# P.V in runs of 16 units over two shared PSUM banks, and a prologue without GpSimd arithmetic

**Trace summary.** How to read it: one execution, slowest core, us unless ns; L and a number is a source line. 1 busy time by engine, 2 the same in 40 slices (tenths; PEclk the granted TensorE clock), 3 DMA queues, 4 the chain that set the end, 5 groups by cost and what they waited for, 6 DMA issues and landing times.

```text
span 5227.7 us, 103925 instructions; the slowest of 8 cores (5219.0 to 5227.7 us)
## 1 busy us (share of the span) xinstructions
PE 4741.5 (91%) x33728; PEld 1762.3 (34%) x33728; DVE 2373.4 (45%) x3102; ACT 4539.2 (87%) x4692; POOL 692.8 (13%) x615
## 2 busy tenths in 40 slices
PE   5556999999999999999999999999999999998888
PEld 2222333333333333333333333333333333332222
DVE  6995665566556653333323333333333333332223
ACT  3336999999999999999999999999999999999986
POOL 6772222122211110000000000000000000000000
PEclk8778999999999999999999999999999999999999
DMA  6655423532443233222223222222223222223213
GB/s 177 179 169 156 108 76 103 145 89 76 124 109 108 75 104 96 86 84 61 67 71 93 72 65 69 85 78 73 63 66 105 59 61 69 59 87 121 93 69 114
DMA packets 149430, 491.52 MB, mean 94 GB/s; under 512 B 23776, under 2 KB 40544, under 8 KB 132096
## 3 DMA queue, kind: packets, MB, share of 16 engines
q1 hardware_dynamic: 125616, 392.96, 24.6%
q0 software_dynamic: 23312, 91.91, 6.5%
HBM read 419.90 MB, written 113.12 MB: 102 GB/s over the span
## 4 chain that ended last, share of the span: by engine, by line
PE 74%; ACT 12%; DVE 7%; issue 5%; DMA 1%; DVEq 0%; ACTq 0%; SPq 0%; POOL 0%; POOLq 0%
PE psc L827 19%; PE ppv L843 14%; PE pf L881 14%; ACT ring L1032 12%; PE pf L857 9%; PE pf L890 7%; PE pf L758 5%; PE pf L773 3%; PE pf L898 2%; DVE ph L1175 2%; DVE ring L1166 1%; DVE pvs L1161 1%; DVE ph L1133 1%; PE psc L830 1%; DVE ph L1130 0%
## 5 line engine op out<-in xcount | busy, mean ns | idle before, releaser
L1032 ACT ACTIVATE ring<-psc,cbias 128x1024 bf16<-128x1024 f32 x4096 | 4229.5, 1146 | 387.5 <-PE psc L830 386.9
L827 PE MATMUL psc<-qb,kb 64*128 64x512 bf16 x4096 | 1381.1, 383 | 198.5 <-ACT ring L1032 193.4
L830 PE MATMUL psc<-qb,kb 64*128 64x512 bf16 x4096 | 1400.8, 387 | 0.0
L843 PE MATMUL ppv<-ring,vb 128*64 128x512 bf16 x4096 | 1133.7, 389 | 1.5 <-DVE pvs L1279 1.2
L845 PE MATMUL ppv<-ring,vb 128*64 128x512 bf16 x4096 | 1134.3, 389 | 0.0
L827 PEld LDWEIGHTS psc<-qb,kb 64*128 64x128 bf16 x4096 | 315.5, 93 | 1313.0 <-issue 1311.6
L881 PE MATMUL pf<-ph 128*128 128x512 bf16 x3072 | 724.7, 378 | 16.8 <-issue 9.9
L843 PEld LDWEIGHTS ppv<-ring,vb 128*64 128x64 bf16 x4096 | 348.2, 109 | 618.1 <-issue 465.7
L857 PE MATMUL pf<-ring,onesz 128*32 128x512 bf16 x8192 | 498.3, 385 | 12.4 <-DVE ph L1213 3.8
L881 PEld LDWEIGHTS pf<-ph 128*128 128x128 bf16 x3072 | 270.6, 97 | 401.0 <-issue 128.1
L1272 DVE TENSOR_TENSOR zacc<-pf,zacc 128x512 f32<-128x512 f32 x192 | 132.8, 692 | 540.8 <-PE pf L857 540.8
(11 more groups left out here) (108 smaller groups left out, 3934.5 us busy)
## 6 DMA issues: line engine op xcount, KB each, us to landing
ph<-xn_scr SPq DMA_DIRECT2D x63, 1024.0 KB, 5.8
ph<-wg_bf SPq DMA_DIRECT2D x192, 256.0 KB, 2.6
ph<-wu_bf SPq DMA_DIRECT2D x192, 256.0 KB, 2.6
ph<-wd_bf SPq DMA_DIRECT2D x64, 768.0 KB, 4.4
ph<-cs_t SPq DMA_DIRECT2D x71, 512.0 KB, 7.8
ring<-x_t SPq DMA_DIRECT2D x16, 2048.0 KB, 13.7
xn_scr<-ph SPq DMA_DIRECT2D x16, 1024.0 KB, 6.1
kb<-kt_scr SPq DMA_DIRECT2D x128, 128.0 KB, 3.7
```

The costliest lines, as they stand in the source:

```text
L827: te.matmul(sbank(b), kb[0:64, c * 128:(c + 1) * 128], qb[0:64, qt * TT:(qt + 1) * TT], start=True, stop=True, tile_position=(0, 0))
L830: te.matmul(sbank(b + 1), kb[64:128, c * 128:(c + 1) * 128], qb[64:128, qt * TT:(qt + 1) * TT], start=True, stop=True, tile_position=(64, ...
L843: te.matmul(ppv[0:64, :], vb[:, c * 128:c * 128 + 64], pr[:, 0:512], start=c == 0, stop=c == NCH - 1, tile_position=(0, 0))
L1032: sc.activation(out=slot(g), in_=psc[:, 512 * b:512 * b + 1024], func=AF.Exp, bias=cbias[:, 0:1], scale=1.0).then_inc(a_exp, 1)
```

**Timings so far.**

- time, median of 2 runs: 5307.18 us (5227.53 to 5386.83)
- profiled execution, its own time: 5229.26 us
- span of its slowest core (core 7), of all cores: 5227.7 us, 5219.0 to 5227.7 us
- busy: TensorE, ScalarE, VectorE, GpSimd: 91%, 87%, 45%, 13%
- chain that ended last, by engine: PE 74%, ACT 12%, DVE 7%, issue 5%
- largest group: exponentials on ScalarE, 4096 of 1146 ns: 4229.5 us busy, 387.5 us idle before them

**Task.**

```python
xn = _layernorm(x, axis=-1)
# attention on xn
qkv = jnp.einsum('bnc,cd->bnd', x, w_qkv).reshape(B, N, 3, NUM_HEADS, HEAD_DIM)
q = _rmsnorm(q, q_scale)
k = _rmsnorm(k, k_scale)
q, k = _apply_rope(q, k)
q = q.astype(jnp.float32) * HEAD_DIM ** (-0.5)
logits = jnp.einsum('bqhd,bkhd->bhqk', q, k)
attn = jax.nn.softmax(logits, axis=-1)
out = jnp.einsum('bhqk,bkhd->bqhd', attn, v).reshape(B, N, C)
s = jnp.einsum('bnc,cd->bnd', out, w_proj) + b_proj
# feed-forward on xn, integer weights times 1/127
gate = jnp.einsum('bsd,hd->bsh', x, wg)
up = jnp.einsum('bsd,hd->bsh', x, wu)
h = jax.nn.silu(gate) * up
g = _silu(jnp.einsum('bsh,dh->bsd', h, wd))
x = x + s * g
```

**Change tried.** P.V of a block's 16 units is issued in three runs of 6, 5 and 5 units, in iterations 0, 2 and 4 of a period of 8, as one accumulation group in bank `pf0`; VectorE adds its result to an accumulator in SBUF once a block (before: one copy every fourth block). `zsum` comes in iteration 5, fillers in 1, 3, 6 and 7. Fillers use either bank (`pf0` in iteration 6, else `pf1`), and each waits for the event before it in its own bank only. Gate and up groups alternate in pairs, so tanh and its product run once for two of them, on 1024 columns. In the prologue GpSimd's cast, its 3 of 8 chunks of the LayerNorm and its squares go: ScalarE casts x and squares K and Q from PSUM, VectorE takes all 8 chunks. In the loop GpSimd still squares K and Q. Rope and RMS steps on VectorE are placed in smaller pieces, and the room for them is worked out from the evictions of each iteration. The diff, cut:

```diff
@@ -48,7 +47,12 @@
         eng.wait_ge(self.sem, self.n)
 
 
+SLOT = (1, 3, 6, 7)
+PVS = {0: (0, 6), 2: (6, 11), 4: (11, 16)}
...
@@ -105,37 +109,45 @@
         sl += [None, None, None]
         for ft in range(NTO):
             n0 = NHC * ft
-            for n in range(3):
-                sl.append(("g", n0 + n))
-            for n in range(NHC):
-                sl.append(("u", n0 + n))
-                if n + 3 < NHC:
-                    sl.append(("g", n0 + n + 3))
+            sl += [("g", n0), ("g", n0 + 1)]
+            for n in range(0, NHC, 2):
+                if n + 2 < NHC:
+                    sl += [("g", n0 + n + 2), ("g", n0 + n + 3)]
+                sl += [("u", n0 + n), ("u", n0 + n + 1)]
             for m in range(NC * ft, NC * (ft + 1)):
                 sl += [("d", m, 0), ("d", m, 1), ("d", m, 2)]
+
+        self.slot_at = [2, 3] + [8 * v + 4 + r for v in range(NB) for r in SLOT]
+        self.slot_at = [i for i in self.slot_at if i < NI + 2]
         for qt in range(NQT - 1):
-            first = 4 * (4 * ((NPAIR - 1) * NQT + qt + 1) + 2)
+            first = self.slot_at.index(8 * (4 * ((NPAIR - 1) * NQT + qt + 1) + 1) + 4 + SLOT[0])
             while len(sl) < first:
                 sl.append(None)
             sl += [("o", qt, oo) for oo in range(NC)]
-        while len(sl) < 4 * NB:
-            sl.append(None)
-        assert len(sl) == 4 * NB, len(sl)
+        assert len(sl) <= len(self.slot_at), len(sl)
+        self.at = {s: self.slot_at[k] for k, s in enumerate(sl) if s is not None}
...
+        last = [0, 0]
+        for i in range(NI + 2):
+            v, j = divmod(i - 4, 8)
+            s = self.group_at.get(i)
+            if j == 4 and v >= 0:
+                s = ("pv", v)
+            elif j == 5 and v >= 0:
+                s = ("z", v)
+            if s is None:
+                continue
+            b = 0 if j in (4, 6) else 1
+            self.event[s] = len(self.event)
+            self.bank[s] = b
+            self.before[s] = last[b]
+            last[b] = len(self.event)
         self.last_of_load = {}
-        for k, s in enumerate(self.slots):
+        for s in self.slots:
             if s is None:
...
-            def cast(t):
-                gp.wait_ge(s_xf[t % 3], 16 * (t // 3 + 1))
-                if t:
-                    gp.wait_ge(p_s1, t)
-                gp.tensor_copy(out=xb[:, :, :], in_=xf[t % 3][:, :, :]).then_inc(q_xb, 1)
+            def squares(j, f):
+                gp.wait_ge(v_f, ev(("h", j, f)))
+                if j - 2 >= NPJ:
+                    gp.wait_ge(p_f, ev(("b", j - 2)))
+                else:
+                    gp.wait_ge(p_b, min(j - 1, NPJ))
+                gp.tensor_tensor(out=sq[j % 2][f][:, :], in0=raw[j % 2][f][:, :],
+                                 in1=raw[j % 2][f][:, :], op=ALU.mult).then_inc(q_sq, 1)
 
             load_w(0)
-            cast(0)
-            for u in range(NT + 1):
-                if u < NT:
-                    if u + 1 < NT:
-                        cast(u + 1)
-                    n = NC - NDL
-                    xt = xf[u % 3]
-                    gp.wait_ge(a_rstd, u + 1)
-                    gp.wait_ge(a_xsq, u + 1)
-                    tick.up(gp.tensor_tensor(
-                        out=xt[:, NDL:NC, :], in0=xt[:, NDL:NC, :],
-                        in1=rstd[:, :].unsqueeze(1).to_broadcast([128, n, TT]), op=ALU.mult))
-                    tick.hold(gp)
-                    gp.wait_ge(v_b, u + 1)
-                    if u >= 2:
-                        gp.wait_ge(p_v, 2 * (u - 1))
-                        gp.wait_ge(p_h, 2 * (plan.pre_jobs[u - 2][-1] + 1))
-                        gp.wait_ge(g_xn[u % 2], 16 * (u // 2))
-                    gp.tensor_tensor(
-                        out=xp[u % 2][:, NDL:NC, :], in0=xt[:, NDL:NC, :],
-                        in1=brow[:, :].unsqueeze(1).to_broadcast([128, n, TT]), op=ALU.subtract
-                        ).then_inc(q_ln, 1)
-                if u >= 1:
-                    for j in plan.pre_jobs[u - 1]:
-                        for f in range(2):
-                            gp.wait_ge(a_raw, 2 * j + f + 1)
-                            if j >= 2:
-                                gp.wait_ge(p_b, j - 1)
...
-                te.wait_ge(q_sq, 2 * (j + 1))
+                if j < NPJ:
+                    te.wait_ge(a_sq, 2 * (j + 1))
+                else:
+                    te.wait_ge(q_sq, 2 * (j + 1 - NPJ))
                 te.matmul(out, bones[:, :], sq[j % 2][0][:, :], start=True, stop=False)
                 te.matmul(out, bones[:, :], sq[j % 2][1][:, :], start=False, stop=True
...
@@ -834,43 +804,45 @@
             def pv(g):
                 Q, c = divmod(g, NCH)
                 P, qt = divmod(Q, NQT)
-                if c == 0 and Q:
-                    te.wait_ge(v_pv, Q)
-                if qt == 0 and c % 16 == 0:
-                    te.wait_ge(s_v[c // 16], 16 * (P + 1))
+                first, last = g % 16 == 0, g % 16 == 15
+                if first:
+                    te.wait_ge(v_f, plan.before[("pv", g // 16)])
+                    if qt == 0:
+                        te.wait_ge(s_v[c // 16], 16 * (P + 1))
                 te.wait_ge(a_exp, g + 1)
                 pr = slot(g)
-                te.matmul(ppv[0:64, :], vb[:, c * 128:c * 128 + 64], pr[:, 0:512],
-                          start=c == 0, stop=c == NCH - 1, tile_position=(0, 0))
-                te.matmul(ppv[64:128, :], vb[:, c * 128 + 64:(c + 1) * 128], pr[:, 512:1024],
-                          start=c == 0, stop=c == NCH - 1, tile_position=(0, 64)
-                          ).then_inc(p_pv, 1)
-
-            def zsum(blk):
-
-                te.wait_ge(v_f, plan.event[("z", blk)])
-                te.wait_ge(a_exp, 16 * blk + 16)
+                te.matmul(pf[0][0:64, :], vb[:, c * 128:c * 128 + 64], pr[:, 0:512],
+                          start=first, stop=last, tile_position=(0, 0))
+                i = te.matmul(pf[0][64:128, :], vb[:, c * 128 + 64:(c + 1) * 128],
+                              pr[:, 512:1024], start=first, stop=last, tile_position=(0, 64))
+                if last:
+                    i.then_inc(p_f, 1)
+
+            def zsum(v):
+
+                te.wait_ge(v_f, plan.before[("z", v)])
                 for k in range(8):
-                    pr = [slot(16 * blk + 2 * k), slot(16 * blk + 2 * k + 1)]
+                    pr = [slot(16 * v + 2 * k), slot(16 * v + 2 * k + 1)]
                     for q in range(4):
                         hh, odd = divmod(q, 2)
-                        i = te.matmul(pf[32 * q:32 * (q + 1), :], onesz[:, :],
+                        i = te.matmul(pf[1][32 * q:32 * (q + 1), :], onesz[:, :],
                                       pr[odd][:, 512 * hh:512 * (hh + 1)], start=k == 0,
                                       stop=k == 7, tile_position=(0, 32 * q))
                 i.then_inc(p_f, 1)
 
             def group(s):
-                te.wait_ge(v_f, plan.event[s])
+                te.wait_ge(v_f, plan.before[s])
...
-                if j == 0 and blk:
-                    pv(16 * blk - 4)
-                    pv(16 * blk - 3)
-                    zsum(blk - 1)
-                elif j == 1 and blk:
-                    pv(16 * blk - 2)
-                    pv(16 * blk - 1)
-                elif j in (2, 4, 6) and blk < NB:
-                    for k in range(4):
-                        pv(16 * blk + 2 * j - 4 + k)
-                if j % 2 and blk < NB and plan.slots[4 * blk + j // 2] is not None:
-                    group(plan.slots[4 * blk + j // 2])
+                v, j = divmod(i - 4, 8)
+                if j in PVS and v >= 0:
+                    for k in range(*PVS[j]):
+                        pv(16 * v + k)
+                elif j == 5 and v >= 0:
+                    zsum(v)
+                elif i in plan.group_at:
+                    group(plan.group_at[i])
 
 
             qt = NQT - 1
-            outs = [sbank(k) for k in range(6)] + [pf[:, :], ppv[:, :]]
...
@@ -953,13 +920,20 @@
             sc.preload_act_table_set("natural_log_exp_and_others")
             sc.wait_ge(v_con, 1)
 
+            def cast(t):
+                sc.wait_ge(s_xf[t % 3], 16 * (t // 3 + 1))
+                if t:
+                    sc.wait_ge(p_s1, t)
+                sc.activation(out=xb[:, :, :], in_=xf[t % 3][:, :, :], func=AF.Copy
+                              ).then_inc(a_xb, 1)
+
             def square(t):
-                sc.wait_ge(s_xf[t % 3], 16 * (t // 3 + 1))
                 if t:
                     sc.wait_ge(p_s2, t)
                 sc.activation(out=xsq[:, :, :], in_=xf[t % 3][:, :, :], func=AF.Square
                               ).then_inc(a_xsq, 1)
 
+            cast(0)
             square(0)
             for u in range(NT + 2):
                 if u < NT:
@@ -972,13 +946,14 @@
                         sc.wait_ge(a_rstd, u)
```

(143 more changed lines are left out.)

204 lines of the change are left out of this document (92 added, 112 removed).

**Forecast.** VectorE was taken to bound the prologue and TensorE the loop: 5229 - 88 (prologue) - 130 (loop) = 5011 us, with a little added for an unseen collision, 5030 us; range 4930 to 5160 us.

**Effect.** Change in run time: -7.2%.

The changed kernel takes 0.928 of the time before (95% interval 0.925 to 0.931): about 4850 us where the kernel before takes 5227 us. The profiled execution took 4850.87 us, its slowest core (core 4) 4848.2 us.

What follows compares the result with a forecast made beforehand.

Steps and rivals of the forecast that it cites:

- The prologue is bound by VectorE, and GpSimd's large passes hold up its short products: Prologue, 24 us a tile: without GpSimd's passes two 512-column products lose about 6.1 us, smaller ones some 1.5 us.
- 18.5 us a tile, 88 us in all: Prologue: 16 us of VectorE work a tile, 18.5 us taken with ScalarE's work partly ahead; 16 x 5.5 = 88 us saved.
- The loop gains 2.7%, 130 us: Loop of 4810 us: TensorE's 57 us wait (2%) and similar ones go, plus fewer switches and shorter tanh; 130 us.
- Fewer switches, 0.1 us or so each: Loop, TensorE: two switches fewer in a block of 18.7 us, at 0.1 us or so each, within the 130 us.
- Shorter tanh work: Loop: shorter tanh work counted within the 130 us, with no size of its own.
- VectorE's 192 more additions fit; if it were late, 5300 us: Loop: VectorE busy 305 of 800 us; counter-case, late evictions lose 1 us in each of 256 blocks; slower put at 0.05.

**Why the prediction was right in direction and too small.**

The main cause of the gain: the new order of TensorE's work in the loop together with the second bank for fillers. Each iteration has one kind of work beside the scores, and a filler hardly ever waits for VectorE to empty its bank, so that ScalarE, which needs about 4380 us for its work in the loop, hardly waits any more. ScalarE's idle time before the exponentials fell from 387.5 to 121.1 us, and the loop from 4780 to 4503 us. With the old order of TensorE's work put back (and the one bank for fillers that goes with it) the loop took 4721 us; with the new order and one bank for fillers and softmax sums 4797 us, more than before. Order and bank don't add up: three groups now follow each other, and with one bank each would wait for VectorE; the old order kept these waits short, with a light iteration or two P.V units in between. Under the new order the second bank is worth 294 us. What it would bring under the old one was not tried, since P.V holds the other bank there all the time.

How the parts compare shows in TensorE's starts in the feed-forward stage (1800 to 4200 us), added up by block; a block fell from 18.74 to 17.57 us:

| us a block | before | old order and one bank put back | after |
|---|---|---|---|
| scores of an iteration's second unit, beyond 0.22 us after the first's (waits for ScalarE) | 0.96 | 0.53 | 0.33 |
| fillers and softmax sums, beyond 0.31 us after the matmul ahead of them (taken as waits for a bank) | 0.42 | 0.47 | 0.04 |
| two more changes from one kind of matmul to another, at 0.31 instead of 0.22 us | 0.18 | 0.18 | 0 |

So of what order and bank bring in that stage, some 0.8 us a block, about half is waits for a bank, a quarter waits for ScalarE and a quarter fewer changes. The bank alone isn't the cause: all waits for it before the change, 0.42 us a block, make an estimated 108 us in 256 blocks, of the loop's 276.

- *Size of the whole.* 5030 us was forecast from a kernel before of 5229 us, a gain of 199 us; like for like it was about 378 us, the time some 4850 us. That lies below the range of 4930 to 5160 us. The median of all executions, 5137 us, falls inside the range by luck: it doesn't measure the change.
- *The prologue is bound by VectorE, and GpSimd's large passes hold up its short products.* Right. A product of 512 columns fell from 3.6 to 0.69 us. With GpSimd multiplying data of its own beside the changed kernel, such products took 2.1 to 2.4 us and the loop started 174 us later, though nobody waited for GpSimd. The Trainium skill, "SBUF — State Buffer", section "SBUF: two separate sides", says that VectorE and GpSimd share a pair of ports, as an exclusive lock held for a whole instruction, also when a VectorE operation has two SBUF inputs and GpSimd's reads SBUF. By that rule a short product waits for one GpSimd instruction and then runs at its own speed; the trace agrees, with 1.4 to 1.7 us added to each short product, and no more than 1.7 and 1.2 us to the two passes eight times as long (4.42 us without it).
- *18.5 us a tile, 88 us in all.* Nearly right: 16.2 us a tile, and 101 us (not 16 times the 7.6 us of a tile, since the first tiles gained less). The sum of VectorE's work, 16 us, was right, with some luck: the LayerNorm pass was put at 4.5 us "at the rate of the short product", but 0.69 us for 512 columns would be 5.5 us for 4096; it took 4.42. The 2.5 us added for waits did not come: before the product that follows ScalarE's reciprocal deviation VectorE was idle for 1.6 us over ten tiles together.
- *The loop gains 2.7%, 130 us.* This is the step that failed, by size: it gained 276 us, 5.8%. It took TensorE's visible waits, 57 of 2800 us, as what can go, since TensorE looked 96% to 97% busy. That busy time held waits: TensorE's matmul ends are modelled, and scores that came 0.29 us behind the ones before, instead of 0.22 us, count as work. Over 2400 us the scores' waits for ScalarE were 123 us where TensorE's row has 51, and fillers and sums waited another 53 us; the second bank, which took most of these 53 away, has no term in the sum at all. ScalarE's row, 221 us over the 2800 us, is 7.9%, and ScalarE had no other waits there; shorter tanh work apart, it bounded the gain from above, and the feed-forward stage took 6.2% less time a block (18.74 to 17.57 us).
- *Fewer switches, 0.1 us or so each.* Right: from one kind of matmul to the next it is 0.31 us from start to start, within a kind 0.22. With P.V in five runs instead of three, two of them beside fillers, a block of that stage took 0.43 us more and the loop 73 us; 0.18 us of the 0.43 are the two switches, 0.20 us later scores, the price of the unevenness.
- *Shorter tanh work.* Small, as thought: 125.3 us of ScalarE became 101.7 us.
- *VectorE's 192 more additions fit; if it were late, 5300 us.* They fit. VectorE is busy 311 of 800 us, and TensorE's visible waits for evictions are 5.5 us before P.V over the whole run. The danger was real all the same, though for another reason than a late queue: the next group in the same bank starts only 1.29 us after the scores behind a group, and where two groups follow each other in one bank that wait is paid even if VectorE is idle.

Left open: the 58 us by which the kernel with the old order put back still beats the loop before. In the feed-forward stage it has fewer waits of TensorE for ScalarE (0.53 us a block, before 0.96); which of the changes it keeps brings that (tanh over two groups, P.V's gathering, the finer placement of VectorE's steps) was not tried. Outside that stage the other 218 us were not split.

**What to carry to other kernels.**

When two engines feed each other through a few buffers, read the wait of the engine whose ends are measured, or the spacing of TensorE's starts: a busy TensorE can hide its waits in modelled matmuls. Give each turn of the loop one piece of similar length, and then look at what the new neighbours share; two groups in a row need two banks, or as much other work between them as the bank is away, however idle the evicting engine is. And before work is given to GpSimd to relieve VectorE, compare VectorE's short products beside it with those alone.

**What the runs showed of the hardware.**

- A PSUM bank's turn-around was 1.29 us, from the scores that follow one group to the start of the next group in the same bank, with an eviction of 0.69 us (1.31 us in the kernel before); with a free bank the next group starts 0.53 us after these scores.
- TensorE's starts at a granted clock of 1.00 and with nothing to wait for: 0.22 us from one unit of 512 columns to the next of its kind, 0.31 us where the kind changes. Scores that waited for an exponential started 0.144 us after its end.
- GpSimd's multiplications of 1024 columns beside the prologue took 2.2 us each where VectorE had only short products (four in 8.99 us), and added 1.4 to 1.7 us to each of those; in the 200 us from 100 us on VectorE then showed 193.48 us busy and GpSimd 172.09 us. Busy time in the profile includes such waits.
- TensorE's mean granted clock in the prologue (100 to 300 us) was 0.78 before, with TensorE busy 109 of 200 us, 0.88 after, with 153 us, and 0.73 with GpSimd busy, with 107 us: means between the levels of 1.2 GHz (0.50) and 2.4 GHz (1.00). From 1800 to 4200 us it was 1.00 (2.4 GHz), before and after. The shorter prologue kept TensorE busier and had the higher clock as well.
